# A further condition for the indirect puts of the expert passes: the products of the pair two further on

### Which function is being tuned?

```python
x = x + xattn(ctx_1024, layernorm(x), Wq, bq, Wk, bk, Wv, bv, ln_gamma, ln_beta)
tokens = layernorm(x)
weights = softmax(tokens @ gate_w.T)
top2_w, top2_idx = top_k(weights, 2)
y = relu(einsum('nh,edh->ned', tokens, expert_w) + expert_b)
x = x + sum(take_along_axis(y, top2_idx) * top2_w)
```

### What does the change do?

Before GpSimd puts pair n it now also waits until TensorE has finished the products of pair n + 2 (at the end of a pass, the last pair's). The last trip of each pass is written out behind the loop instead of being its last round.

```diff
+AHEAD = 2
...
             def put(k, i):
                 for j in range(PAIRS):
-                    pool.wait_ge(s_sum2, pair_number(k, i, j) + 1)
+                    number = pair_number(k, i, j)
+                    pool.wait_ge(s_sum2, number + 1)
+                    ahead = number + 1 + AHEAD
+                    pool.wait_ge(s_py, min(ahead, (k + 1) * TRIPS * PAIRS) if isinstance(ahead, int) else ahead)
                     settle(pool, s_passed[1])
                     for t in range(2 * j, 2 * j + 2):
                         pool.indirect_dma_start(
...
-            expert_bodies(pool, put, 0)
-            expert_bodies(pool, put, 1)
+            expert_bodies(pool, put, 0, peel_last=1)
+            expert_bodies(pool, put, 1, peel_last=1)
```

### Where does the old version spend its time?

How to read it: one execution, slowest core, us unless ns; L and a number is a source line. 1 busy time by engine, 2 the same in 40 slices (tenths; PEclk the granted TensorE clock), 3 DMA queues, 4 the chain that set the end, 5 groups by cost and what they waited for, 6 DMA issues and landing times.

```text
span 958.4 us, 22860 instructions
## 1 busy us (share of the span) xinstructions
PE 766.7 (80%) x5487; PEld 664.6 (69%) x5488; DVE 685.2 (71%) x2801; ACT 614.9 (64%) x1722; POOL 587.1 (61%) x705
## 2 busy tenths in 40 slices
PE   4999999999999999999972466777675598777760
PEld 3777778787887878878861466766665597777650
DVE  5888999898998989899973346666655365555540
ACT  4787889898998989899960334545544364545540
POOL 3367766565665656656650176677767277777775
PEclk9999999999999999999975789999998699999995
DMA  7445443233232223223216688888887799999952
GB/s 213 145 129 162 136 139 100 83 99 94 83 104 84 88 84 109 83 90 102 67 52 188 211 291 273 285 302 288 299 276 256 260 381 318 298 304 296 308 182 77
DMA packets 106734, 175.86 MB, mean 183 GB/s; under 512 B 24486, under 2 KB 55721, under 8 KB 106665
## 3 DMA queue, kind: packets, MB, share of 16 engines
q1 hardware_dynamic: 79788, 99.57, 34.6%
q0 software_dynamic: 24576, 74.54, 20.8%
q10 hardware_dynamic: 2304, 1.08, 0.4%
HBM read 87.75 MB, written 87.39 MB: 183 GB/s over the span
## 4 chain that ended last, share of the span: by engine, by line
DVE 27%; issue 22%; PE 17%; DMA 14%; POOL 9%; ACT 5%; SPq 4%; ACTq 1%; DVEq 0%; POOLq 0%
POOL out_rows L596 5%; DMA bins<-row_in,put_at 5%; DMA out_rows<-xh,put_at 4%; DVE st L972 4%; POOL bins L596 4%; DMA row_in<-bins 4%; DVE mv L977 3%; PE ps_q L667 3%; DVE st L1108 3%; DVE scaled L1063 3%; DVE att L1050 3%; DVE x L1076 1%; DVE kvm L1056 1%; PE ps_ht L727 1%; PE ps_mg L655 1%
## 5 line engine op out<-in xcount | busy, mean ns | idle before, releaser
L596 POOL DMA_INDIRECT bins<-row_in,put_at x144 | 141.5, 983 | 94.9 <-issue 75.6
L596 POOL DMA_INDIRECT out_rows<-xh,put_at x144 | 145.4, 1009 | 60.4 <-issue 37.8
L581 POOL DMA_INDIRECT bins<-rows x128 | 130.8, 1022 | 76.0 <-POOL rows L575 50.7
L667 PE MATMUL ps_q<-h_t,wq 128*128 128x256 f32 x512 | 132.3, 380 | 8.0 <-ACT h_t L877 8.0
L541 POOL TENSOR_TENSOR c_rest<-c_sb,c_head 128x240 fp32r<-128x240 f32 x64 | 44.7, 698 | 124.6 <-DVE x L1076 120.1
L667 PEld LDWEIGHTS ps_q<-h_t,wq 128*128 128x128 f32 x512 | 91.5, 190 | 25.7 <-issue 10.6
L785 PE MATMUL ps_q<-we_head,row_head 128*128 x288 | 87.1, 302 | 10.7 <-DVE row_rest L1235 10.7
L818 ACT ACTIVATE lnv<-mv,eps 128x2 f32<-128x2 f32 x192 | 55.4, 288 | 43.1 <-DVE mv L977 40.0
L556 POOL TENSOR_TENSOR x_beta<-xh,beta_sb 128x512 f32<-128x512 f32 x64 | 82.0, 1281 | 1.2 <-DVE x L1076 1.2
L786 PE MATMUL ps_q<-we_head,row_rest 128*128 x288 | 80.4, 279 | 0.0
L787 PE MATMUL ps_q<-we,row_head 128*128 x288 | 80.3, 279 | 0.0
(11 more groups left out here) (177 smaller groups left out, 2514.7 us busy)
## 6 DMA issues: line engine op xcount, KB each, us to landing
row_in<-bins SPq DMA_DIRECT2D x144, 260.0 KB, 3.6
row_in<-bins SPq DMA_DIRECT2D x144, 132.0 KB, 2.3
xh<-in_x SPq DMA_DIRECT2D x64, 256.0 KB
c_sb<-in_ctx_t SPq DMA_DIRECT2D x64, 120.0 KB, 2.5
we<-in_we_t SPq DMA_DIRECT2D x8, 512.0 KB, 6.4
bins<-zeros SPq DMA_DIRECT2D x4, 1024.0 KB
bins<-zeros SPq DMA_DIRECT2D x16, 256.0 KB, 2.0
bins<-row_in,put_at POOLq DMA_INDIRECT x144, 3.8
```

What stands on the lines that cost most here:

```text
L581: pool.indirect_dma_start(out=bins[0], in_=r[:, t, :], out_offset=bass.IndirectOffsetOnAxis(ap=r[:, t, POS_COL:POS_COL + 1].bitcast(I32), ...
L596: pool.indirect_dma_start(out=bins[1] if k == 0 else out, in_=row_in[:, t, :] if k == 0 else y[:, t, :], out_offset=bass.IndirectOffsetOnA ...
L667: mm = pe.matmul(ps_q[dc][:, 0:S], wq[:, c, dc * P:(dc + 1) * P], h_t[:, c, :, :], start=(c == 0), stop=(c == KC - 1))
```

### How long did it take before?

| what | value |
|---|---|
| median of 3 runs | 964.7 us |
| profiled execution: its own time, and its span | 960.15 us, 958.4 us |
| busy: TensorE, VectorE, ScalarE, GpSimd | 766.7, 685.2, 614.9, 587.1 us |
| GpSimd, puts of pass 0 (144) | 141.5 us busy, 983 ns each |
| GpSimd, puts of pass 1 (144) | 145.4 us busy, 1009 ns each |
| landing of a put of pass 0, median | 3.8 us |
| landing of a load, pass 1 (260 KB), pass 0 (132 KB), median | 3.6, 2.3 us |

### Faster or slower?

The kernel now needs 1.2% more time.

The changed kernel took 975.03 us (median of 10 runs, 971.91 to 977.32) against 964.19 us (10 runs, 960.34 to 965.73): ratio 1.0123, 95% interval 1.0102 to 1.0143. It is slower by 10.8 us.

The account below looks back on a forecast made before the run. The prediction took a ring of waits, not one engine, to bound pass 0; about 19 us more there (3.0 us a pair) and 2 us for its end gave 985 us, 80% range 966 to 1006.

Parts of the forecast that it names:

- no work is removed and pass 0 gets slower by the shorter ring: Pass 0: the change removes nothing; a turn advances four pairs instead of five, about 19 us more.
- the middle between a ring at 3.3 and one that loses nothing at 2.75: Pass 0: 3.0 us a pair, taken between 3.3 (38 us more over 72 pairs) and 2.75 (nothing lost).
- the ring and no engine bounded pass 0 before: Pass 0 before: a ring of waits bounds its 197 us; TensorE is busy 136, GpSimd 141; a turn takes 14.0 us.
- The size, 985 us: Whole kernel: 985 us, with about 19 us more in pass 0 and 2 us for its end.
- the length of a turn with the change: Pass 0: one turn takes 13.1 us, from terms of 9.1, 1.9 and 2.1 us, or 3.3 us a pair.
- the 9.1 us from a landing's start to the transposes: Pass 0, first term of a turn: from the landing's start to the transposes 9.1 us, as before the change.
- The other two terms: Pass 0, rest of a turn: 1.9 us for transposes and products, 2.1 us from the condition to the next landing.
- The idea behind the lower bound: Pass 0: transfers overlap less, landing and load shrink by a quarter (2.1 us, an estimate), a pair takes 2.75 us.
- Pass 1 unhurt: Pass 1: loads don't wait for puts, GpSimd sets the pace and is behind, so the new condition is met already.
- About 2 us for the end of pass 0: End of pass 0: its last puts wait for the last products, 2 us added.
- The strongest way to the other side: DMA engines pace pass 0; held-back puts let loads through sooner, 10 us of stalls lost: 955 us; chance of faster 0.08.

### Why was the prediction right, and where its size was off?

**The main cause.** In pass 0 rows go round a ring: a put lands, SyncE loads the next pair into its buffer, TensorE transposes that, and this sets free a later put. Before the change one turn of the ring reached the put five pairs further on, because VectorE's sum of pair n comes behind its work on pair n + 3. The change ties the put of pair n to the products of pair n + 2, and TensorE transposes pair n + 4 ahead of those; now a turn reaches four pairs. The kernel went from 964.19 to 975.03 us, and pass 0 from 196.5 to 210.0 us between its first and last put. Three runs show that the ring is the cause. With the transposes one pair later in pass 0 and the new wait untouched, the kernel took 960.27 us against 960.21 for the kernel before. With a wait for the products of the pair three further on, in pass 0 alone (three pairs a turn), it took 1033.81 us. With 12 pairs of buffers instead of 8 the new wait cost 0.7 us (959.69 against 959.01).

**That no work is removed and pass 0 gets slower by the shorter ring** was right: a turn that reached five pairs reaches four. The pace came near too: 3.0 us a pair was forecast, (759.2 - 549.2) / 71.5 = 2.94 was measured, 2.75 before. But the 3.0 was the middle between a ring at 3.3 and one that loses nothing at 2.75, and no row spoke for the middle; that it came so near is in part luck. The busy time of GpSimd in the pass is 141 us in both.

**That the ring and no engine bounded pass 0 before** was half right. GpSimd's 141 us busy leave out the time between its puts: one starts 1.27 us after the other even when nothing is waited for, and with 12 pairs of buffers the pass ran at 2.6 us a pair (184.5 us), 12.9 us for five pairs. The ring alone, added up from medians over the pass, needed 12.6 us for its five: 7.6 us from the start of a pair's second put to the transposes of the pair that it lets in, 2.9 to the sum and 2.1 to the next second put. So the two were nearly level, and the waits cost 12 of the 196.5 us. With four pairs a turn GpSimd would need 10.3 us and the ring, by the medians given below, 11.4, so now the ring paces the pass.

**The size, 985 us, was 10 us too high.** The step that failed is the length of a turn with the change, put at 13.1 us, with the middle between that and an estimated 11.0 us taken at the end. Its mis-sized term is the 9.1 us from a landing's start to the transposes. It was read from a single turn at the start of the pass, whose landing took 4.62 and whose load 3.77 us. In the median over the pass this stretch took 7.6 us before and 7.2 us with the change. The other two terms held: 1.9 us forecast and 2.1 measured for transposes and products, 2.1 and 2.1 from the condition to the next landing; together 11.4 us. The turns of the changed kernel in the middle of the pass took 12.1 us (617.13 to 629.26) and 12.0 us. By the pace a turn is 4 x 2.94 = 11.8 us. Pass 0 became 13.5 us longer in the trace where 19 were forecast. The idea behind the lower bound was that landing and load shorten by a quarter when fewer transfers overlap. From before to after, the stretch of both shortened by 0.4 us only, and the median load did not shorten (2.3 and 2.5 us); with three pairs a turn the stretch took 6.5 us.

The Trainium skill, "DMA: Bandwidth & Descriptors", section "Anatomy of one DMA — SWDGE (gpsimd) path", gives such a DMA about 2.0 us fixed and the bytes at 436 GB/s beside it; for a put of 128 rows of 2,080 bytes that is 2.6 us, an estimate. The trace agrees where puts run nearly alone (2.73 us with three pairs a turn, 2.76 us for the last put of pass 0) and not where they crowd (3.1 to 4.5 us in most turns of the changed kernel's chain).

**Pass 1 unhurt** was right. The put there is not what loads wait for; GpSimd is behind and sets the pace, and the new wait is met when it is asked. With the new wait in pass 0 alone the kernel took 970.65 us, ratio 1.0108 (1.0070 to 1.0145), which overlaps the ratio of the full change, 1.0123. In the trace the puts of pass 1 took 187.1 us, 188.0 before.

**About 2 us for the end of pass 0** were forecast. The trace shows 1.8 us more (19.5 against 17.7) between the last put of pass 0 and the first of pass 1, and besides a stall ahead of it. TensorE waited for a load from 736 us on (1.68 us busy in 5), its granted clock then fell to the lower of its two levels (a mean of 0.63 over the next 4 us), and it worked one pair at 0.21 us a product step where 0.12 is usual. Windows of the changed kernel (stretch and length, busy us of PE, PEld, DVE, ACT and POOL, clock, DMA share, GB/s):

```profile
736.00:741.00 5.00, 1.68 (x14) 1.48 (x13) 1.48 (x3) 1.11 (x3) 3.84 (x4) 0.96 0.87 276
741.00:745.00 4.00, 4.00 (x25) 4.00 (x24) 1.48 (x3) 1.66 (x4) 0.30 (x1) 0.63 0.33 125
```

With the new wait in pass 0 alone the clock stayed at 1.00 in this stretch and pass 0 was 2.4 us shorter, 207.6 us. So this part of the traced cost need not occur in every execution.

**The strongest way to the other side**, that the transfers and not the ring pace pass 0 and held puts let loads through sooner, did not come. The median load took 2.5 us, 2.3 before. With 12 pairs in the ring and without the new wait, pass 0 fell to 184.5 us: there was room for the transfers to go faster.

### What carries over to other kernels?

Count how many items one turn of a buffer ring really covers: the number of buffers less the distance that the fixed order of each engine puts between a load and the release of a buffer. An extra wait is free while it is met in time. Here a wait for the products of the next pair was free (ratio 1.0003) and one for those of the pair after it dear (1.0123); ask which transposes, loads or copies stand ahead of the awaited instruction in its own engine's queue. Changing that order (960.27 us, 960.21 for the kernel before) or giving the ring more buffers (959.69 us with the wait, 959.01 without) took the cost away without touching the wait. And read the length of a turn from many turns: the one that was read here was among the longest of its pass.

### What did the runs show of the hardware?

Leaving TensorE to wait in every turn costs twice. With three pairs a turn its granted clock over pass 0 was 0.80, against 0.94 before (0.91 with the change); in many turns the transposes of a pair took 1.11 us instead of 0.66 and each product step 0.21 instead of 0.12 us, right behind a wait for a load. The products of 29 of the 72 pairs took over 2 us where 1.7 is usual (3 pairs before, 10 with the change). The window of that pass:

```profile
551.00:818.00 267.00, 164.66 (x1048) 155.64 (x1048) 112.78 (x262) 91.98 (x196) 139.83 (x144) 0.80 0.61 208
```

TensorE was busy 164.66 us there for the work that took 141.94 us with the change and 136.03 before. These longer steps stand on the ring. A turn of three pairs took 11.1 us by the pace (3 x 3.7), hardly less than the 11.8 of four, although the stretch from a landing's start to the transposes was 0.7 us shorter (6.5 against 7.2).
